# One hand-written list that orders all work of an attention and feed-forward block on eight cores

## The chip, the cores and the metric

The kernel runs on the 8 cores of one Trainium2 chip. Each core has its own TensorE (PE: matrix products), VectorE (DVE), ScalarE (ACT), GpSimd (POOL) and SyncE (SP, which here only issues transfers). Each engine works through its instructions in the order in which they were written and meets the others through semaphores. The metric is the time of one execution in microseconds (us), that of the slowest core. Lower is better.

## What is computed

A layer of a transformer with float32 inputs: 4 batches of 2048 tokens, 256 channels, 16 heads of 16 channels each, and a feed-forward of 1024 hidden units with binarised weights. Cut to what matters:

```python
xn = layernorm(x)
q, k, v = xn @ Wq + bq, xn @ Wk + bk, xn @ Wv + bv          # split in 16 heads
energy = q @ k.T + bias_table[clip(i - j + N - 1, 0, 498)]   # per head
att = softmax(energy / (sqrt(256) * clip(temperature, 0.1, 10)))
attention = (att @ v) @ Wp + bp
bw = mean(abs(w), axis=1) * sign(w)                          # for w1 and w2
ffn = gelu(xn @ bw1.T + b1) @ bw2.T + b2
out = x + attention + ffn
```

## The kernel before

**Tiling.** Two cores share a batch; each has 1024 of its 2048 tokens as queries, in two chunks of 512 (QCHUNKS), and all 2048 as keys, in four chunks (CHUNKS). A pair of one head and one query chunk is a round: 16 heads by 2 chunks are 32 rounds. The queries' energies are computed twice in each round. The first time it is for the softmax's maximum: 16 units (`max_unit`, L506), each one product of 128 queries by 512 keys into one of three PSUM banks, which DVE reduces along the keys (`reduce_unit`, L926; in every second round four of the 16 also add the position bias, L923). The second time the energies come out turned, 128 keys by 512 queries (`scores`, L527, with the bias by L535 in four tiles of every second round), two tiles into one of two ring slots of two banks each, and ACT takes a slot with one exponential over 128x1024 (`exponentials`, L725): 8 of these per round. Four groups of products with the values follow (`times_v`, L551, a "quad" of four key tiles, float32). The sixteen partial rows are then copied (L732, ACT), split in a high and a low float16 half (`split_att`, POOL L1049 and L1118), summed by a product (`sum_att`, L561), divided (L948, L950, DVE), and POOL adds the value bias (`add_bv`, L1170).

**The maximum's way back.** After the 16th unit DVE takes the peak (`take_peak`, L931), POOL splits it (L1144 to L1146), PE turns it (`turn_peak`, L568), DVE copies it (L938) and SP sends it with two small transfers (L401) to the rows of `q_stack` that `scores` of that round reads.

**Operands** are split in a high and a low float16 part, so that products run on float16 with float32's accuracy. At the start the largest weight and bias must be known (`largest`, DVE L853 to L863, after seven loads on one semaphore, `w_loaded`), then spread over the partitions by PE (`spread_bound`, L453), turned into a power of two (`inverse`, L868 to L876) and applied to the weights (`w_part`, ACT L685; `split_w`, DVE L908). The tokens are normalised by ACT (L678), turned by PE (L446) and split by ACT and DVE (L691, L833). Then come six early projections for the first 8 heads (`early_qk`, L462), eight value projections (`values`, L484) and six late projections for the other 8 heads (`late_qk`, in the ring).

**Feed-forward.** `hidden` makes two hidden tiles of 512 tokens (L590, L591) in a ring slot, ACT applies Gelu (L761), POOL splits them in three operations (`split_hidden`, L1152, L1049, L1154). `ffn_out` (L601, L602) makes 128 tokens of output with 16 products in one of the three banks of the maxima, and DVE scales it (`take_y`, L976). `add_base` (POOL, L1160) adds it to the input.

**What sets the order.** `schedule()` gives each piece a due time on a scale on which two maxima are one unit of time (`EXP_LAG`, `TURN_LAG`, `PV_LAG` and the like), sorts them, and all engines walk through the same sorted list `STEPS` and take their own parts of it. The preparation stands before the list, written out by hand for each engine. Both hidden pairs of a group have nearly one due time, so they stand side by side. The output of the second chunk's feed-forward has its due time after the last maximum.

## Time and profile before

| | |
|---|---|
| median of 3 runs | 466.94 us (466.81 to 467.39) |
| profiled execution | 467.0 us, slowest core (core 3) 464.9 us from first to last instruction |
| all cores | 461.7 to 464.9 us, mean granted TensorE clock 0.993 to 0.996 |
| busy share of PE, DVE, ACT, POOL | 91%, 82%, 76%, 43% |
| matrix products | 2924 |

The span of the profile leaves 2.1 us of the execution's time outside. A window row gives, for a stretch of the span, how many us of it each engine was busy. PE's share must be read with care: a product's record runs until its result is out, while the next one is already streaming, and two products that use different halves of the array's rows run at the same time. A PE that shows 98% can have room.

### The profile page before, as it was taken

The page shows a single profiled execution, that of the slowest core. Times are in us where ns is not written, and L with a number is a line of the kernel's source. Part 1 is how long each engine was busy: PE and PEld are TensorE (multiplying, and loading weights), DVE is VectorE, ACT ScalarE, POOL GpSimd, SP SyncE. Part 2 cuts the span into 40 slices and gives each one's busy share as a digit, 9 for nine tenths or more (in the row PEclk, how much of TensorE's full clock was granted, in tenths as well). Part 3 has the DMA queues.
Part 4 walks back from the last instruction along what each step waited for, and adds up shares of the span by engine and source line. Part 5 has one row for each costly group of instructions (what it writes and reads, how often), then busy time and mean ns, then how long its engine had stood idle before and what let it go on. Part 6 is the DMA issues. An engine that isn't in the chain of part 4 may idle for free.

```text
span 464.9 us, 8367 instructions; the slowest of 8 cores (461.7 to 464.9 us)
## 1 busy us (share of the span) xinstructions
PE 421.3 (91%) x2924; PEld 136.6 (29%) x2924; DVE 379.9 (82%) x818; ACT 352.5 (76%) x377; POOL 202.0 (43%) x288
## 2 busy tenths in 40 slices
PE   1176998999999999999999999999999999999996
PEld 1132642222222222243223222222222222223534
DVE  1777778999996996968996987999999999999123
ACT  3276658888888989846888989888788888888480
POOL 8237176322222484856222584872222222223252
...
GB/s 159 223 100 86 62 48 88 82 38 77 67 49 93 25 37 78 34 71 12 85 31 92 24 43 73 35 81 37 79 39 76 62 56 91 24 2 2 0 1 90
DMA packets 26777, 28.51 MB, mean 61 GB/s; under 512 B 5376, under 2 KB 19456, under 8 KB 26736
## 3 DMA queue, kind: packets, MB, share of 16 engines
...
## 4 chain that ended last, share of the span: by engine, by line
PE 51%; DVE 36%; ACT 5%; issue 4%; DMA 2%; SPq 1%; ACTq 0%
DVE peaks L926 30%; PE ps L551 14%; PE ps L506 13%; PE ps L527 5%; PE ps L462 4%; ACT exps L725 3%; PE ps L484 3%; PE ps L535 2%; DMA bqk_col<-in_bk 2%; PE ps L601 2%; PE ps L621 2%; PE ps L590 2%; PE ps L602 2%; PE ps L591 1%; PE ps L561 1%
## 5 line engine op out<-in xcount | busy, mean ns | idle before, releaser
L725 ACT ACTIVATE exps<-ps,exp_scale 128x1024 f32<-128x1024 f32 x256 | 272.2, 1113 | 61.6 <-PE ps L527 47.0
L926 DVE TENSOR_REDUCE peaks<-ps 128x1 f32<-128x512 f32 x448 | 282.0, 680 | 17.8 <-PE ps L506 17.6
L506 PE MATMUL ps<-k_stack,q_stack 48*128 48x512 f16 x512 | 163.9, 386 | 7.0 <-DVE peaks L926 3.1
L527 PE MATMUL ps<-q_stack,k_stack 50*128 50x512 f16 x512 | 137.9, 381 | 4.5 <-ACT exps L725 2.3
L551 PE MATMUL ps<-exps,v_ones 128*32 128x512 f32 x1024 | 136.4, 605 | 0.0
L1144 POOL TENSOR_SCALAR peak_rest<-peak 128x4 f32<-128x4 f32 x32 | 7.1, 222 | 196.0 <-DVE peak L931 196.0
L506 PEld LDWEIGHTS ps<-k_stack,q_stack 48*128 48x128 f16 x512 | 41.2, 93 | 169.0 <-DVE peaks L926 135.9
L923 DVE CUSTOM_DVE_ANT_0 ps<-ps,bias_max 128x512 f32<-128x512 f32 x64 | 43.5, 702 | 16.4 <-PE ps L506 14.8
L1049 POOL TENSOR_TENSOR early<-early,zero_col 128x512 f16<-128x512 f32 x32 | 33.3, 1040 | 11.4 <-DVE x_in L950 7.7
L1118 POOL TENSOR_TENSOR early<-early 128x512 f16<-128x512 f32 x32 | 37.0, 1158 | 2.5
L527 PEld LDWEIGHTS ps<-q_stack,k_stack 50*128 50x128 f16 x512 | 27.7, 94 | 15.3 <-ACT exps L725 8.5
L551 PEld LDWEIGHTS ps<-exps,v_ones 128*32 128x32 f32 x1024 | 20.1, 108 | 30.4 <-issue 28.2
L732 ACT ACTIVATE early<-ps 128x512 f32<-128x512 f32 x32 | 19.2, 600 | 3.4 <-PE ps L551 3.4
L1154 POOL TENSOR_TENSOR hid_parts<-early,hid_parts 128x512 f16<-128x512 f32 x16 | 18.5, 1158 | 1.3
L1099 POOL TENSOR_TENSOR k_part<-qk_val,k_part 128x512 f16<-128x512 f32 x8 | 9.7, 1218 | 20.9 <-DVE k_part L842 19.0
L446 PE MATMUL ps<-ident,early 128*128 128x128 f32 x32 | 6.0, 351 | 13.1 <-ACT early L678 13.1
L1049 POOL TENSOR_TENSOR hid_parts<-early,zero_col 128x512 f16<-128x512 f32 x16 | 16.6, 1040 | 1.3
L1152 POOL TENSOR_TENSOR early<-early,hid_inverse 128x512 f32<-128x512 f32 x16 | 16.6, 1040 | 0.0
L561 PEld LDWEIGHTS ps<-fold,early 128*128 128x128 f16 x256 | 8.5, 96 | 26.1 <-DVE peaks L926 24.3
L535 PE MATMUL ps<-bias_exp,flip 128*128 128x128 f16 (+1 forms) x128 | 16.1, 248 | 0.0
L601 PE MATMUL ps<-sign,hid_parts 128*128 128x256 bf16 x64 | 14.5, 273 | 0.9 <-DVE peaks L923 0.8
L602 PE MATMUL ps<-sign,hid_parts 128*128 128x256 bf16 x64 | 14.4, 273 | 0.0
...
## 6 DMA issues: line engine op xcount, KB each, us to landing
...
bias_exp<-bias_dram SPq DMA_DIRECT2D x16, 256.0 KB, 4.4
...
```

Of the source, the lines that this page charges most:

```text
L506: pe.matmul(ps[:, max_slot(place), :], q_stack[rows, n % SLOTS, queries], k_stack[rows, n % SLOTS, pair * CHUNK:(pair + 1) * CHUNK], start ...
L527: last = pe.matmul(ps[:, bank + half, :], k_stack[rows, n % SLOTS, i * P:(i + 1) * P], q_stack[rows, n % SLOTS, c * CHUNK:(c + 1) * CHUNK] ...
L535: last = pe.matmul(ps[:, bank + half, 0:width], flip16[:, :], bias_exp[:, n % 2, 2 * half + part, 2 * P - width:2 * P], start=False, stop= ...
L551: last = pe.matmul(ps[g * VCOLS:(g + 1) * VCOLS, ATT_BANK, :], v_ones[:, key_tile, n, :], exps[:, tile % RING, :], start=quad == 0, stop=q ...
L601: pe.matmul(dst, hid_high[:, m, cols], sign2[:, m, :], start=m == 0, stop=False)
L602: last = pe.matmul(dst, hid_low[:, m, cols], sign2[:, m, :], start=False, stop=m == HT - 1)
L725: act.activation(exps[:, at:at + len(tiles), :], ps[:, bank:bank + len(tiles), :], ACT.Exp, scale=exp_scale[:, 0:1]).then_inc(ring_taken, 1)
L732: act.activation(att, ps[:, ATT_BANK, :], ACT.Copy).then_inc(att_copied, 1)
L923: dve.tensor_tensor_reduce(out=src, in0=src, in1=near, scale=1.0, scalar=-3.0e38, op0=ALU.add, op1=ALU.max, accum_out=into).then_inc(unit_ ...
L926: dve.tensor_reduce(into, src, AX.X, ALU.max).then_inc(unit_done, 1)
L1049: return pool.tensor_tensor(to, what, zero_col[:, 0:1].to_broadcast([P, what.shape[1]]), ALU.add)
L1118: pool.tensor_tensor(att_parts[:, 1, :], att, att_parts[:, 0, :], ALU.subtract).then_inc(att_split, 1)
```

## The change

- **One list.** `schedule()` now reads a string `ORDER` of some 1,300 letters, each letter one piece of work, with the preparation in it too. A line of the string holds the 16 maxima (`m`) of one round, except the first, which holds the preparation. All engines walk through it as before.
- **Smaller pieces.** A hidden tile (`H`), half an output tile of the feed-forward (`y`), half a value projection (`v`), half a late projection (`l`), one normalised tile (`n`), one turned tile (`t`), one of three steps of `split_hidden` (`h`) is now a piece of its own. `att_split` (`d`), POOL's split of the attention rows, has its own place instead of following the copy.
- **Feed-forward output through the ring**: `ffn_out` takes a ring slot, ACT copies it to `y_val`, POOL multiplies by the row `alpha2`. DVE's `take_y` is gone. All eight output tiles stand before the last maximum.
- **Value bias as a row**: since the softmax's weights sum to one, the value bias adds bv @ Wp to each output row. It is computed once (two products in `alphas`, and POOL's `widen_bv`) and added to `b2_row`. `add_bv` (32 times on POOL) is gone, and the turn of the output waits for DVE's division.
- **Preparation**: the table, the two biases (as rows, turned by PE instead of loaded column by column) and the temperature are loaded on ACT's queue; each weight has its own semaphore; the value weights have their own power of two; the load of the second token chunk stands ahead of the value weights; `w1`, `w2` and the rows are loaded later, at their places in the list. PE begins with 24 products of 128x128 whose result is not used (`warm`). Three banks instead of four serve the projections.
- **The last round**: ACT's copy of the attention rows writes the high half directly, and DVE, not POOL, makes the low half.

```diff
-        steps += [(made + 0.1, "att", h), (made + (SUM_LAG if h < ROUNDS - QCHUNKS else END_SUM_LAG), "sum", h)]
...
-                special.append((at + 2 * SPAN * group - 4 + 0.1 * i, "hidden", f, (m, m + 1)))
...
-        out_at = at + 3 * SPAN + 5 if f == 0 else SPAN * ROUNDS + 1.2
+ORDER = """
+B0Mr1Wn2nGntMtt3rW4ntnMtnijnzi5jnrttptGipwWwinnnZeKeE6eejjMttnuEtfpfteQriWijnjneFwntnqtttEifFijj&eqeeEfeFFeqUEfFeq
+mEmvmm%vvfsmmqmvvmmvmomFvvmmmqvvm%smkv
...
+mXkPSXmXmmPaTXmmXmPmXmPmmXmXPXmmPdammXkXSPPTXXOXOXdXPXPaSXdXPXPSXXOPPJadJSJJ
+"""
...
+    for letter in "".join(ORDER.split()):
+        kind, *args = ITEMS[letter][count[letter]]
...
-            sp.dma_start(w_qkv[:, 1], weight(wk)).then_inc(w_loaded, 16)
-            sp.dma_start(w_qkv[:, 0], weight(wq)).then_inc(w_loaded, 16)
-            sp.dma_start(w_qkv[:, 2], weight(wv)).then_inc(w_loaded, 16)
-            sp.dma_start(scale[:, :], row_on_all(temperature)).then_inc(w_loaded, 16)
-            sp.dma_start(tab_in, tab).then_inc(w_loaded, 16)
-            sp.dma_start(bqk_col[:, 0, :], bq.rearrange("(k p) -> p k", p=P),
-                         allow_slow_non_contiguous=True).then_inc(w_loaded, 16)
-            sp.dma_start(bqk_col[:, 1, :], bk.rearrange("(k p) -> p k", p=P),
-                         allow_slow_non_contiguous=True).then_inc(w_loaded, 16)
...
+            sp.dma_start(w_qkv[:, 1], weight(wk)).then_inc(w_loaded[0], 16)
+            sp.dma_start(w_qkv[:, 0], weight(wq)).then_inc(w_loaded[1], 16)
+            load_x(CHUNK_ORDER[1])
+            sp.dma_start(w_qkv[:, 2], weight(wv)).then_inc(wv_loaded, 16)
...
+            act.dma_start(tab_in, tab).then_inc(small_loaded, 16)
+            act.dma_start(bqk_rows[0:KT, :], bq.rearrange("(k p) -> k p", p=P)).then_inc(small_loaded, 16)
+            act.dma_start(bqk_rows[KT:2 * KT, :], bk.rearrange("(k p) -> k p", p=P)).then_inc(small_loaded, 16)
+            act.dma_start(scale[:, :], row_on_all(temperature)).then_inc(temperature_loaded, 16)
...
+            def take_y(place, f, t):
+
+                act.wait_ge(ring_ready, place + 1)
...
+                act.activation(y_val[:, t, :], ps[:, RING_BANKS[place % 2], 0:EMB], ACT.Copy).then_inc(ring_taken, 1)
...
-            def add_bv(h):
-                n, c = head_round(h)
...
+                link(pool.tensor_tensor(b2_row[:, :], b2_row[:, :], bv_row[:, :], ALU.add))
...
+            def split_last_att():
+
+                h = ROUNDS - 1
+                dve.wait_ge(att_copied, h + 1)
+                dve.wait_ge(unit_done, SUM_DONE[h - 1])
+                dve.tensor_tensor(att_parts[:, 1, :], ps[:, ATT_BANK, :], att_parts[:, 0, :],
+                                  ALU.subtract).then_inc(att_split, 1)
```

**DVE at the start.** BN_STATS and BN_AGGR are the moments of a chunk, `ends` the largest values. Before, from its first work on:

```order
L816 BN_STATS stats<-x_in 128x6 x4
L819 BN_AGGR moments<-stats 128x2 x4
L825 RECIPROCAL rstd<-std 128x4
L826 SCALAR_TENSOR_TENSOR shift<-moments,rstd 128x4
L853 TENSOR_REDUCE ends<-early 128x1
L854 TENSOR_REDUCE ends<-early 128x1
L855 TENSOR_REDUCE ends<-bqk_col 128x1
L856 TENSOR_REDUCE ends<-exps 16x1
```

Now:

```order
L956 TENSOR_REDUCE ends<-bqk_rows 4x1
L957 TENSOR_REDUCE ends<-exps 16x1
L958 SCALAR_TENSOR_TENSOR ends<-ends 128x1
L960 SCALAR_TENSOR_TENSOR ends<-ends 128x1
L962 TENSOR_SCALAR exps<-ident,ends 128x128
L925 BN_STATS stats<-x_in 128x6 x4
L928 BN_AGGR moments<-stats 128x2 x4
L967 TENSOR_REDUCE ends<-early 128x1
L934 RECIPROCAL rstd<-std 128x4
L935 SCALAR_TENSOR_TENSOR shift<-moments,rstd 128x4
L967 TENSOR_REDUCE ends<-early 128x1
```

The biases and the table come first, each weight is taken by itself, and the value weights (L854 before) moved behind the third chunk's moments.

**ACT around the first Gelu**: exponentials of two tiles, the copies of the attention rows (`early<-ps`) and Gelu. Before:

```order
L725 ACTIVATE exps<-ps,exp_scale 128x1024 x4
L761 ACT_TABLE_LOAD
L761 ACTIVATE early<-ps,b_col,gelu_scale 128x512 x4
L725 ACT_TABLE_LOAD
L725 ACTIVATE exps<-ps,exp_scale 128x1024 x4
```

Now:

```order
L858 ACT_TABLE_LOAD
L858 ACTIVATE early<-ps,b_col,gelu_scale 128x512 x2
L827 ACTIVATE early<-ps 128x512
L858 ACTIVATE early<-ps,b_col,gelu_scale 128x512 x2
L817 ACT_TABLE_LOAD
L817 ACTIVATE exps<-ps,exp_scale 128x1024 x9
L827 ACTIVATE early<-ps 128x512
L817 ACTIVATE exps<-ps,exp_scale 128x1024
L858 ACT_TABLE_LOAD
L858 ACTIVATE early<-ps,b_col,gelu_scale 128x512 x2
L817 ACT_TABLE_LOAD
```

Gelu stood in four groups of four and now stands in two of four and four of two, so table loads go from 10 to 14 in the whole kernel.

**PE at the end**, after the last exponential's scores: L551 and L634 are the products with the values, L621 and L719 the output projection, L561 and L644 the sum, L610 (before) and L708 the turn of the output. Before:

```order
L551 MATMUL ps<-exps,v_ones 32x512 x4
L621 MATMUL ps<-wproj,xt_high 128x256 x6
L561 MATMUL ps<-fold,early 128x32 x8
L621 MATMUL ps<-wproj,xt_high 128x256 x4
L610 MATMUL ps<-ident,x_in 128x128 x4
L621 MATMUL ps<-wproj,xt_high 128x256 x4
```

Now:

```order
L634 MATMUL ps<-exps,v_ones 32x512 x8
L719 MATMUL ps<-wproj,xt_high 128x256 x4
L644 MATMUL ps<-fold,early 128x32 x8
L719 MATMUL ps<-wproj,xt_high 128x256 x8
L708 MATMUL ps<-ident,x_in 128x128 x4
L719 MATMUL ps<-wproj,xt_high 128x256 x4
```

One pair of projections more stands between the last values and the turn.

## Rows read from the trace of the kernel before

**Rows 1.** The page: busy time by engine, then the chain that ended last, by line.
```profile
PE 421.3 (91%) x2924; PEld 136.6 (29%) x2924; DVE 379.9 (82%) x818; ACT 352.5 (76%) x377; POOL 202.0 (43%) x288
...
DVE peaks L926 30%; PE ps L551 14%; PE ps L506 13%; PE ps L527 5%; PE ps L462 4%; ACT exps L725 3%; PE ps L484 3%; PE ps L535 2%; DMA bqk_col<-in_bk 2%; PE ps L601 2%; PE ps L621 2%; PE ps L590 2%; PE ps L602 2%; PE ps L591 1%; PE ps L561 1%
```

**Rows 2.** Windows cut at the rounds: start:end, length, busy time by engine (instructions), clock, DMA.
```profile
40.40:60.00 19.60, 16.18 (x116) 10.28 (x117) 13.62 (x25) 13.15 (x13) 8.24 (x9) 0.91 0.45 87
60.00:96.70 36.70, 33.70 (x207) 11.04 (x210) 31.72 (x64) 27.78 (x33) 18.90 (x20) 1.00 0.29 63
96.70:118.60 21.90, 21.46 (x159) 5.48 (x162) 21.20 (x45) 18.08 (x19) 6.17 (x12) 1.00 0.28 61
...
140.50:166.60 26.10, 25.00 (x174) 6.89 (x175) 21.45 (x45) 23.31 (x25) 12.26 (x18) 1.00 0.25 52
...
192.80:222.60 29.80, 28.52 (x222) 11.28 (x225) 23.35 (x49) 18.28 (x19) 17.38 (x21) 1.00 0.24 45
...
296.80:428.80 132.00, 129.52 (x942) 33.11 (x941) 127.81 (x266) 109.10 (x110) 43.57 (x79) 1.00 0.26 51
428.80:452.80 24.00, 23.79 (x201) 11.58 (x198) 5.53 (x15) 16.10 (x17) 10.60 (x12) 1.00 0.01 2
452.80:464.90 12.10, 7.55 (x44) 5.80 (x40) 3.93 (x7) 0.60 (x1) 2.51 (x3) 0.96 0.25 87
```

**Rows 3.** PE in a plain round, in order of time: start, us, engine, line, tiles.
```profile
113.49 1.06 PE L551 MATMUL ps<-exps,v_ones 128*32 128x512 f32 x8
114.49 0.39 PE L506 MATMUL ps<-k_stack,q_stack 48*128 48x512 f16 x1
...
115.66 0.39 PE L506 MATMUL ps<-k_stack,q_stack 48*128 48x512 f16 x1
115.98 1.07 PE L551 MATMUL ps<-exps,v_ones 128*32 128x512 f32 x8
```

**Rows 4.** The start, in order of time, all engines; in brackets idle time before.
```profile
1.76 0.47 SPq L348 DMA_DIRECT2D early<-in_wq  x1
...
4.15 1.40 DVE L816 BATCH_NORM_STATS2 stats<-x_in 128x6 f32<-128x256 f32 x4 [3.25 <-DMA x_in<-in_x]
...
14.06 1.22 DVE L853 TENSOR_REDUCE ends<-early 128x1 f32<-128x1024 f32 x1 [7.35 <-DMA bqk_col<-in_bk]
...
22.79 0.14 DVE L876 TENSOR_SCALAR w_inverse<-w_inverse 128x1 f32<-128x1 f32 x1
...
26.14 0.61 PE L462 MATMUL ps<-xt_high,w_high 128*128 128x512 f16 x1 [1.91 <-DVE w_low L908]
...
40.36 0.39 PE L506 MATMUL ps<-k_stack,q_stack 48*128 48x512 f16 x2 [0.28 <-DMA k_stack<-k_part]
```

**Rows 5.** Transfers by line: KB each, us from issue to landing.
```profile
early<-in_wq SPq DMA_DIRECT2D x1, 256.0 KB, 5.4
```

**Rows 6.** ACT around the first hidden tiles, in order of time.
```profile
147.17 1.28 ACT L761 ACT_TABLE_LOAD   x1
...
152.06 1.28 ACT L725 ACT_TABLE_LOAD   x1
153.36 4.13 ACT L725 ACTIVATE exps<-ps,exp_scale 128x1024 f32<-128x1024 f32 x4
```

**Rows 7.** DVE in the same stretch.
```profile
150.91 0.70 DVE L923 CUSTOM_DVE_ANT_0 ps<-ps,bias_max 128x512 f32<-128x512 f32 x1 [3.50 <-PE ps L506]
```

**Rows 8.** The page's groups: POOL's longest step; columns: busy, mean ns, idle before.
```profile
L1144 POOL TENSOR_SCALAR peak_rest<-peak 128x4 f32<-128x4 f32 x32 | 7.1, 222 | 196.0 <-DVE peak L931 196.0
...
L1154 POOL TENSOR_TENSOR hid_parts<-early,hid_parts 128x512 f16<-128x512 f32 x16 | 18.5, 1158 | 1.3
```

**Rows 9.** The end, in order of time.
```profile
444.74 6.20 ACT L725 ACTIVATE exps<-ps,exp_scale 128x1024 f32<-128x1024 f32 x6
...
453.56 1.04 POOL L1049 TENSOR_TENSOR early<-early,zero_col 128x512 f16<-128x512 f32 x1 [3.69 <-ACT early L732]
...
456.39 1.99 PE L621 MATMUL ps<-wproj,xt_high 128*128 128x256 f32 x8
```

671 lines of the change are left out of this document (383 added, 288 removed).

## The prediction

> **What bounds the kernel now.** Read the busy shares first [rows 1]: PE 91%, DVE 82%, ACT 76%. That points to PE, but the chain names DVE's maxima (30%) ahead of everything, so the shares don't settle it. The windows cut at the rounds do [rows 2]. A plain pair of rounds takes 21.90 us, or 10.95 each, and DVE is busy for 21.20 of them (97%). The last six pairs before 428.8 run at the same pace (132.0 / 12 = 11.0). Whether PE could go faster is read inside a round: from one quad of value products (L551) to the next but one quarter of a round later lie 2.49 us [rows 3]. The quad itself holds PE for 1.00 (113.49 to 114.49). Before the next quad come four maxima units and two pairs of scores, of which the last unit starts at 115.66 only after a wait for DVE; half-height products run side by side, and I charge these six 1.2, a choice. So PE needs about 2.2 of 2.49, or with the sum and the turn (0.3 each) 9.4 of 10.95. A plain round is bound by DVE, with some 1.5 us of room on PE.
>
> The rest of the time lies in four places. The first maximum starts at 40.36 [rows 4]. The first rounds have holes: from 40.4 to 96.7 DVE is busy 45.3 of 56.3 us [rows 2]; four peaks (64 maxima) are taken by then. From 96.7 to 428.8 stand 14 pairs in 332.1 us. Nine are plain; four pairs with a group of hidden tiles take 26.1 to 26.2, the one with the first chunk's output 29.8. Against 14 x 21.9 = 306.6 that is 25.5 us too much. During a hidden group PE runs four tiles in one piece and DVE stands still for 3.50 us [rows 7]. The last part, from the last maximum to the end, is 24.0 + 12.1 = 36.1 us, in which DVE works 9.5 [rows 2]. The sum: 40.4 + 56.3 + 332.1 + 36.1 = 464.9, the span; the execution adds 2.1 (467.0), and it stands 0.06 above the median of 466.94.
>
> **Part 1, to the first maximum: 40.4 becomes 33.5.** DVE waits until 14.06 for the bias load, a column of single elements, though the query weights landed at 1.76 + 5.4 = 7.2 [rows 4, 5]. Now biases and table come as rows on another queue. From there I walk DVE's new order with old durations: moments of the first chunk cannot start before 4.15; small maxima 1.5, moments 1.8, two weights 0.7 each, three small ones: the bound is ready at 9.8. Moments of the second chunk 1.8, inverse 0.7: 12.4, against 22.9 before [rows 4]. Then ACT is late: it has four more normalised tiles (0.52 each) and two high halves (0.53) in front of the first weight part, and the third chunk's moments stand in front of its square root, so that part ends near 17.2 and PE's first projection starts near 19.1, 7 us before 26.14. Of 10.4 us won at the inverse 3.4 are lost again. From the first projection to the first maximum it was 14.2 us, mostly splits on POOL and transfers in single file; the projections are in halves now, but POOL's bias split (5.4 us) stands ahead of all of them. I keep 14.4. The first load of the value weights, the later rows and `w1`, `w2` lie beside this. Bounds: 27 (nothing lost after the inverse: 40.4 - 10.4 = 30, and 3 more by halves) and 40.4 (no gain, if all loads share the same time).
>
> **The queue of ACT.** Before, one semaphore waited for seven loads of one queue, and the last of them, two columns of biases, sets the start [rows 4]. The Trainium skill ("DMA: Bandwidth & Descriptors", section "Issuing engines are not separate DMA queues") says that transfers issued by different engines run on the same 16 DMA engines and that a second issuer saves only issue time. By that rule the small loads would still share the stretch with the tokens; no run here shows it yet. If they landed with the query weights at 7.2 instead of at 4.1, DVE would do the moments meanwhile blocked behind them (its order has the small maxima first), and the inverse would come 3.1 later: a rival below.
>
> **Part 2, four rounds: 56.3 becomes 45.5.** The first line of the list mixes 16 maxima with 11 half value projections (six 256-column products, 0.75 with the change of operand) and reaches PE's 11 us; I take 12.0. The next three lines have 16 maxima each and 9 to 10 us of PE work, so DVE's pace holds: 3 x 10.95, and 0.6 for the fill. The late projections, which left holes before, are in halves. The 64th maximum is taken at 33.5 + 45.5 = 79.0 (97 before).
>
> **Part 3, 28 rounds: 332.1 becomes 329.2.** The floor is DVE, 28 x 10.95 = 306.6; DVE's `take_y` (8 x 0.3) goes, 4 us of the work is too small to count. On PE I charge each line of the list: a quad 1.0, a pair of scores 0.28, a unit 0.16, a hidden tile or half output tile 0.97, sum and turn 0.3, the position bias 0.9 in every second line, the alphas 2.6. The second chunk's output, 8 halves, is now in these lines. Where a line comes to more than 10.95, the excess counts: 3.4 us in the line with four hidden tiles and the alphas, 2.8 and 2.3 in two with output tiles and six quads, 1.0 to 1.8 in five, 0.5 to 0.9 in the others: 18.6 together. The old way of a burst (3.9 us of PE work for four tiles cost 4.2) is what the small pieces avoid: DVE has three banks, 1.9 us of maxima, in front of it. To that I add 4.0 for waits of PE at the turn of the peaks: `k` to `T` are 2 or 3 maxima apart in 15 of 31 rounds (5 before), and the split between them takes POOL 0.6 [rows 8] after DVE's 0.2, so PE stands still for about 0.3 each time.
>
> ACT gets 4 more table loads of 1.28 (14 for 10), 8 copies of 0.4, and loses nothing; it had 3.8 us of idle time in a plain pair, and more now that it needs 8 x 1.04 of 10.95. It is cover enough on average. [rows 6] show a load taking 1.28 with the next exponential starting 0.02 after it. The Trainium skill ("ScalarE: Activation LUTs", section "Table sets: the hidden batching unit" and "What ACT_TABLE_LOAD costs") tells to batch calls by set and gives 2.66 us a switch, with a drain of 1.38; the row here disagrees, and by the page's figure the four loads would be 10.6 us of ACT and not 5.1. `add_bv` (POOL, 0.3 x 32) was hidden and counts nothing; that the turn no longer waits for it saves 0.3 once.
>
> **Part 4, from the last maximum: 36.1 becomes 28.8.** Of the first 24.0 us some 7.9 went to the second chunk's output (the first one's price), and ACT worked 16.1. What is left after the last maximum in the list is 13 exponentials, 8 quads, 3 sums, 3 turns: ACT 13 x 1.03 (6.20 for 6 [rows 9]) + 0.6 = 14.0, PE 15.5 by the same charges. I take 16.5. The last 12.1: POOL's 1.04 and its 1.16 are replaced by DVE's 0.7 from PSUM, but PE has six projections (0.95 each) between the last quad and the last turn where it had five: 12.3.
>
> **The sum**: 33.5 + 45.5 + 329.2 + 28.8 = 437.0, and 2.1 outside: **439.1 us**, 5.9% less. The last maximum falls at 408 (428.8).
>
> **The rivals.**
> (a) All small pieces hide under DVE. For it: room of 1.5 us a round is 42 us, the added PE work some 46. Then part 3 is 306.6 + 2: 439 - 20.6 = 418.
> (b) PE's pieces cost what bursts cost. For it: both engines need about the same total, and an in-order PE waits for ring slots as well as banks. Part 3 is then 306.6 + 25.5 + 7.9 (the second output, at the first one's price) = 340, 11 more: 450; with ACT's table loads at their full 5 on the path, 455.
> (c) The start wins little: small loads land late, or the stack's transfers decide. Part 1 is 3 to 7 us longer: 442 to 446; with (b), 453 to 461.
> (d) Slower. The list is rigid, and POOL's pieces (up to 1.16 [rows 8]) can stand in front of the peak's split. If PE then waits for the whole way at `T`, 0.2 + 0.6 + 1.16 + 0.5 = 2.5 us, DVE's banks cover 1.4 and 1.1 are lost in each of 28 rounds: 31 more, 470. It decides from 1.0 us a round (28 us of gain over 28 rounds). Against it: before, POOL's steps stood there too, in 4 of 14 pairs.
> (e) The list doesn't do what it says, because waits outside it (transfers of the stacks, two slots of the ring) set the pace as before and only the ends gain: part 3 stays 332 + 7.9: 450, one more way to (b).
>
> **Chances.** Forecast (430 to 446) 0.50, (a) 0.13, (b) with (e) 0.20, (c) alone or with (b) 0.09, (d) 0.06, about no change 0.02. The range should leave out 2 in 10: (d), half of (a), and the upper end of (b) with (c) go, so 420 to 456. A difference of 0.2% is about what a measurement of this kernel can tell. Faster by more 0.92, within 0.01, slower 0.07.
>
> **What would show it.** Part 1: `w_inverse` near 12.4, first projection near 19, first L589 row near 33.5. Part 2: the fourth peak at 79. Part 3: rounds of 10.95 where the list has no `H` and `y`, no idle time of DVE above 2 us, DVE busy at least 93% between 79 and 408. Part 4: 13 exponentials in at most 17 us, 12 more us to the end. The forecast is wrong if rounds without extra work take 12 us (a wait of PE at the peak's turn or the ring would be named), or if the first maximum comes at 38.

## The result, and the profile after

| | before | after |
|---|---|---|
| median | 467.16 us (466.81 to 468.08, 4 runs) | 436.32 us (434.71 to 437.98, 4 runs) |
| ratio | | 0.935 (95% interval 0.9325 to 0.9382) |
| profiled execution, slowest core's span | 467.0, 464.9 | 436.3, 434.4 (core 4; all cores 427.9 to 434.4) |

The forecast was 439.1, with a sum of four parts. The total came out 2.8 us lower, but two parts missed by 7.5 and 10.3 us in opposite directions. One execution of e7 (487.3 us) and one of the kernel before (494.86) had the cores of one die at a lower clock and are left out of the ratios and of e7's median.

The page of the kernel after: busy time by engine, then the chain that ended last.

```profile
PE 403.1 (93%) x2955; PEld 138.1 (32%) x2955; DVE 375.6 (86%) x813; ACT 355.3 (82%) x390; POOL 197.2 (45%) x259
...
PE 72%; DVE 13%; ACT 4%; DMA 4%; issue 3%; POOL 1%; SPq 1%; ACTq 0%; POOLq 0%; DVEq 0%
PE ps L634 24%; PE ps L589 18%; PE ps L610 11%; DVE peaks L1045 8%; DMA k_stack<-k_part 3%; PE ps L540 3%; ACT exps L817 3%; PE ps L566 3%; PE ps L618 3%; PE ps L698 2%; PE ps L719 2%; PE ps L644 2%; PE ps L699 2%; PE ps L682 1%; PE ps L683
```

Beside [rows 1]: DVE's maxima fell from 30% of the chain to 8%, and the products with the values (L634, L551 before) rose from 14% to 24%. A transfer to `k_stack` is in the chain with 3%.

Windows of the kernel after, cut at the first maximum, the fourth peak and the last maximum (start:end, length, busy time by engine, clock, transfers).

```profile
40.98:90.45 49.47, 47.49 (x288) 18.82 (x288) 43.81 (x83) 36.62 (x40) 13.23 (x18) 0.92 0.23 45
90.45:406.74 316.29, 311.89 (x2419) 96.20 (x2411) 298.00 (x621) 284.64 (x300) 154.40 (x203) 0.99 0.30 60
406.74:434.40 27.66, 22.14 (x163) 11.15 (x159) 8.35 (x19) 13.52 (x15) 4.97 (x7) 1.00 0.11 39
```

In the list the fourth peak now stands 4 maxima behind the 64th, so 4 x 0.66 = 2.6 us belong to the middle part: the 64th maximum is taken at 87.8.

| part | before | forecast | after | miss |
|---|---|---|---|---|
| 1, to the first maximum | 40.4 | 33.5 | 41.0 | +7.5 |
| 2, 64 maxima | 56.3 | 45.5 | 46.8 | +1.3 |
| 3, to the last maximum | 332.1 | 329.2 | 318.9 | -10.3 |
| 4, to the end | 36.1 | 28.8 | 27.7 | -1.1 |

**The start**, where [rows 4] stood before. In order of time, core 4; in brackets idle time before.

```profile
6.23 0.28 DVE L956 TENSOR_REDUCE ends<-bqk_rows 4x1 f32<-4x128 f32 x1 [5.30 <-DMA bqk_rows<-in_bk]
...
14.17 0.15 DVE L990 TENSOR_SCALAR w_inverse<-qk_scale 128x1 f32<-128x1 f32 x1
...
20.52 0.61 PE L540 MATMUL ps<-xt_high,w_high 128*128 128x512 f16 x1 [0.47 <-DVE w_low L1027]
...
32.63 0.38 ACTq L873 DMA_DIRECT2D hid_parts<-in_w2t  x1
...
33.03 0.58 SPq L392 DMA_DIRECT2D k_stack<-k_part  x1
...
33.65 1.37 SPq L393 DMA_DIRECT2D k_stack<-k_part  x1
...
40.98 0.61 PE L589 MATMUL ps<-k_stack,q_stack 48*128 48x512 f16 x2 [5.02 <-DMA k_stack<-k_part]
```

The inverse is ready at 14.2 (22.8 before) and the first projection starts at 20.5 (26.1). Then 5.0 us are lost in front of the first maximum, which starts where it did before. Core 4 is the worst here: on the eight cores this wait is 0 to 5.0 us, 3.3 in the mean. The same view by transfers (KB each, us from issue to landing), up to 42 us:

```profile
hid_parts<-in_w2t ACTq DMA_DIRECT2D x1, 1024.0 KB, 7.9
...
k_stack<-k_part SPq DMA_DIRECT2D x4, 16.0 KB, 5.6
```

The load of `w2` was issued 0.4 us ahead of the first of the transfers for which the first maximum waits.

**Later.** PE works through the alphas in one block, and DVE (2.26 us) and ACT (2.49) wait behind it; a second late transfer comes at 290, and PE's clock falls after the pause.

```profile
134.94 1.84 PE L668 MATMUL ps<-all_ones,hid_parts 128*128 128x1 f32 x16
...
138.10 0.69 DVE L1045 TENSOR_REDUCE peaks<-ps 128x1 f32<-128x512 f32 x1 [2.26 <-PE ps L589]
...
277.75 0.39 SPq L432 DMA_DIRECT2D bias_max<-bias_dram  x1
...
290.32 0.39 PE L589 MATMUL ps<-k_stack,q_stack 48*128 48x512 f16 x1 [2.55 <-DMA k_stack<-k_part]
```

```profile
288.00:290.00 2.00, 0.00 (x0) 0.00 (x0) 0.24 (x1) 0.92 (x1) 0.00 (x0) 1.00 0.46 92
...
292.00:294.00 2.00, 2.00 (x13) 0.20 (x8) 1.96 (x4) 1.62 (x2) 0.41 (x2) 0.50 0.91 134
```

Those two are DVE's only idle times above 2 us between 90 and 407. The turn of the peak waits for nothing (last number, idle before, from the groups of that stretch):

```profile
L651 PE MATMUL ps<-ident,peak_parts 128*8 128x128 f16 x28 | 6.1, 219 | 0.0
```

### The profile page after: what moved, and what is told of

The parts are those of the page before. It is cut to its first block, busy times and chain, and to the rows that moved or that the text cites. A ratio compares the mean times of both kernels' runs of the same rounds, so it can differ in the third digit from the quotient of the medians.

```text
span 434.4 us, 8410 instructions; the slowest of 8 cores (427.9 to 434.4 us)
## 1 busy us (share of the span) xinstructions
PE 403.1 (93%) x2955; PEld 138.1 (32%) x2955; DVE 375.6 (86%) x813; ACT 355.3 (82%) x390; POOL 197.2 (45%) x259
## 4 chain that ended last, share of the span: by engine, by line
PE 72%; DVE 13%; ACT 4%; DMA 4%; issue 3%; POOL 1%; SPq 1%; ACTq 0%; POOLq 0%; DVEq 0%
PE ps L634 24%; PE ps L589 18%; PE ps L610 11%; DVE peaks L1045 8%; DMA k_stack<-k_part 3%; PE ps L540 3%; ACT exps L817 3%; PE ps L566 3%; PE ps L618 3%; PE ps L698 2%; PE ps L719 2%; PE ps L644 2%; PE ps L699 2%; PE ps L682 1%; PE ps L683 1%
## 5 line engine op out<-in xcount | busy, mean ns | idle before, releaser
L589 PE MATMUL ps<-k_stack,q_stack 48*128 48x512 f16 x512 | 136.4, 388 | 10.5 <-DMA k_stack<-k_part 7.6
L634 PE MATMUL ps<-exps,v_ones 128*32 128x512 f32 x1024 | 137.6, 610 | 0.3 <-ACT exps L817 0.2
L610 PE MATMUL ps<-q_stack,k_stack 50*128 50x512 f16 x512 | 112.0, 383 | 1.3 <-ACT exps L817 1.2
L589 PEld LDWEIGHTS ps<-k_stack,q_stack 48*128 48x128 f16 x512 | 36.6, 93 | 130.6 <-DVE peaks L1045 87.8
L1168 POOL TENSOR_TENSOR early<-early,zero_col 128x512 f16<-128x512 f32 x31 | 32.2, 1038 | 54.6 <-DVE x_in L1069 32.4
L1237 POOL TENSOR_TENSOR early<-early 128x512 f16<-128x512 f32 x31 | 35.9, 1158 | 2.4
L610 PEld LDWEIGHTS ps<-q_stack,k_stack 50*128 50x128 f16 x512 | 26.1, 94 | 34.0 <-ACT exps L817 24.6
L634 PEld LDWEIGHTS ps<-exps,v_ones 128*32 128x32 f32 x1024 | 20.5, 108 | 40.6 <-issue 35.9
L1218 POOL TENSOR_TENSOR k_part<-qk_val,k_part 128x512 f16<-128x512 f32 x8 | 9.2, 1155 | 27.2 <-ACT k_part L788 18.8
L827 ACT ACTIVATE early<-ps 128x512 f32<-128x512 f32 (+1 forms) x32 | 19.1, 598 | 1.8 <-PE ps L634 1.2
L644 PEld LDWEIGHTS ps<-fold,early 128*128 128x128 f16 x256 | 9.0, 96 | 15.4 <-DVE peaks L1045 11.7
L805 ACT ACTIVATE v_ones<-ps 128x512 f32<-128x512 f32 x8 | 4.5, 590 | 11.0 <-PE ps L566 11.0
```

The costliest lines, as they stand in the source:

```text
L589: pe.matmul(ps[:, max_slot(place), :], q_stack[rows, n % SLOTS, queries], k_stack[rows, n % SLOTS, pair * CHUNK:(pair + 1) * CHUNK], start ...
L610: last = pe.matmul(ps[:, bank + half, :], k_stack[rows, n % SLOTS, i * P:(i + 1) * P], q_stack[rows, n % SLOTS, c * CHUNK:(c + 1) * CHUNK] ...
L634: last = pe.matmul(ps[g * VCOLS:(g + 1) * VCOLS, ATT_BANK, :], v_ones[:, key_tile, n, :], exps[:, tile % RING, :], start=quad == 0, stop=q ...
L827: act.activation(to, ps[:, ATT_BANK, :], ACT.Copy).then_inc(att_copied, 1)
L1168: return pool.tensor_tensor(to, what, zero_col[:, 0:1].to_broadcast([P, what.shape[1]]), ALU.add)
L1237: pool.tensor_tensor(att_parts[:, 1, :], att, att_parts[:, 0, :], ALU.subtract).then_inc(att_split, 1)
```

## The experiments

All times are medians, each with its ratio to the kernel before on the same chip. Since one execution's slowest core hides a lot, I also read DVE's peaks on every core. The table has means over the eight cores of one profiled execution. The last column says for how many us between the 4th and the last peak the granted clock was 0.50.

| kernel | median, ratio | 4th peak | last peak | from there to the end | at clock 0.50 |
|---|---|---|---|---|---|
| before | 467.16 | 95.1 | 426.5 | 36.5 | 0.0 |
| after | 436.32, 0.935 | 89.0 | 403.1 | 27.6 | 1.7 |
| e1 | 437.01, 0.937 | 90.5 | 405.0 | 27.6 | 1.7 |
| e2 | 450.99, 0.969 | 87.0 | 403.2 | 41.0 | 12.8 |
| e3 | 456.61, 0.978 | 88.0 | 423.8 | 27.6 | 18.8 |
| e4 | 487.03, 1.043 | 95.7 | 437.2 | 39.9 | 8.1 |
| e5 | 433.67, 0.929 | 87.1 | 400.3 | 27.6 | 0.9 |
| e6 | 435.35, 0.932 | 87.8 | 402.3 | 27.6 | 2.1 |
| e7 | 439.26, 0.941 | 88.9 | 405.0 | 27.6 | 4.7 |
| e8 | 438.24, 0.939 | 89.2 | 406.1 | 27.9 | 3.4 |
| e9 | 433.11, 0.928 | 85.8 | 400.1 | 27.6 | 1.7 |
| e10 | 430.58, 0.923 | 83.9 | 397.6 | 27.6 | 1.7 |
| e11 | 453.47, 0.973 | 90.7 | 419.6 | 27.7 | 1.3 |
| e12 | 433.77, 0.928 | 84.5 | 399.1 | 27.6 | 2.6 |

e2 and e3 start exactly as the kernel after does, and their 4th peaks lie 1 to 2 us from its own: a mean of this table is good to about 2 us at the 4th peak.

The clock column matters for the middle. From the sixth line of maxima on the same line takes the same time on every core to a few hundredths where the clock is 1.00, apart from the 22nd and the one behind it, where the late transfer at 290 falls. Where the clock was 0.50, it takes longer: the line with the alphas in the kernel after takes 14.1 us on five cores and 15.7 on the three that had the lower clock in it. Over all such lines of e2, e3 and e7, a microsecond at 0.50 costs 0.4 to 0.5 us. So below I also give the price at full clock: each line is taken from the cores whose clock was 1.00 in it, and the lines are added up.

### What the order is worth: e3, e2 and e4

```diff
-mkXPmXm#mXP&TmXmmAmcmXPXmmHHhm%amHmhmHhm
+mkXPmXm#mXP&TmXmmAmcmXPXmmHHHHhm%ammhmhm
...
-mXmPmmhhXPmmkXSd#ymmyTmXmXmPmXmPamXmXmP
+mXmPmmhhXPmmkXSd#mmyyTmXmXmPmXmPamXmXmP
```

> The kernel after, with the hidden tiles put back side by side in four groups of four (HHHH) and the two halves of each output tile side by side; everything else stands where it stood (two groups need some POOL steps pulled ahead of them). Theory (small pieces are what saves the middle): DVE stands still for about 3.5 us at each group of four and for about 1 at each pair of output halves, as in the kernel before, so the rounds with hidden tiles and outputs grow by 10 to 16 us together: 445 to 451. Rival (a burst costs what its pieces cost, since PE's total is the limit there): 435 to 439, table loads 4 or 6 fewer without effect.

Measured: 456.61, 20.3 us more than the kernel after, above the 10 to 16 that the theory gave. All of it lies between the 4th and the last peak (335.8 us in the means, 314.1 after). DVE in that kernel, in two places:

```profile
139.42 0.69 DVE L1045 TENSOR_REDUCE peaks<-ps 128x1 f32<-128x512 f32 x1 [3.33 <-PE ps L589]
...
242.47 0.70 DVE L1042 CUSTOM_DVE_ANT_0 ps<-ps,bias_max 128x512 f32<-128x512 f32 x1 [2.71 <-PE ps L589]
```

```profile
166.80:173.60 6.80, 6.31 (x28) 0.96 (x27) 4.07 (x9) 4.67 (x5) 0.89 (x1) 0.50 0.64 172
```

The same pieces with the same total work cost 20 us when they stand side by side. Not all of that is the price of bursts. The clock in this kernel was at 0.50 for 18.8 us of the middle (above, core 0), 1.7 in the kernel after. At full clock the bursts cost 14.7 us, which is inside the theory's 10 to 16, and the lower clock takes the other 7.0 of the 21.7 between the two peaks. The kernel before has bursts too and no lower clock in its middle, so bursts alone do not bring it; what does is not shown. DVE's empty banks are not the whole mechanism either: in the 11th line, the dearest (4.75 us more at full clock), PE waited 1.82 us for ACT's Gelu to free a ring slot. The 14.7 us are about half of what the change wins, and they exclude rival (b), that pieces cost what bursts cost.

```diff
-mhdmXkmXPmmXmymmySmaXm%XmPmmXdmXTmXm
+mhdmXkmXPmmXmmmSmaXm%XmPmmXdmXTmXm
...
-mXkPSXmXmmPaTXmmXmPmXmPmmXmXPXmmPdammXkXSPPTXXOXOXdXPXPaSXdXPXPSXXOPPJadJSJJ
+mXkPSXmXmmPaTXmmXmPmXmPmmXmXPXmmPdammXkXSPPTyyXXyyOXyyOXyydXPbXPaSXdXPXPSXXOPPJadJSJJ
```

> The kernel after, with the second chunk's feed-forward output (8 y and the second b) moved from the lines of rounds 24 to 27 behind the last maximum, where the kernel before had it. It prices that one move. Theory (PE's room in the middle lines hides most of it, the tail has no cover): the tail from the last maximum to the end grows from 27.7 by 8 x 0.97 = 7.8 us of PE work less some 1 that lies in PE's waits there, and the middle gets 1 to 3 shorter: 440 to 443. Rival (the move is neutral, as PE is the limit in both places): 435 to 438, with the middle shorter by 6 to 8.

Measured: 450.99, 8 us above the expectation. The last peak did not move (403.2 for 403.1), but the eight halves were not free in the middle: the clock hides their price. Without them seven of the eight cores had 13.7 to 17.1 us at 0.50 between the 4th and the last peak. Core 3, at 1.00 all the way, took 310.4 us from one to the other, and the four such cores of the kernel after 312.7 to 313.3. Added up line by line at full clock, the halves cost 2.4 us in the middle, as the theory had it (1 to 3). Cores 0 and 3 of this run in the same stretch:

```profile
317.00:324.00 7.00, 6.72 (x36) 1.25 (x36) 5.19 (x12) 4.16 (x4) 2.19 (x2) 0.53 0.32 63
```

```profile
317.00:324.00 7.00, 6.89 (x51) 1.60 (x55) 6.57 (x16) 5.62 (x6) 2.32 (x3) 1.00 0.42 69
```

Why the clock fell there is open: on core 0 PE waited at most 0.7 us at a time from 285 to 345 us.

The tail grew by 13.4 us. That is more than the halves' 7.4 us of products. PE in the tail, then POOL:

```profile
429.33 0.37 PE L644 MATMUL ps<-fold,early 128*128 128x32 f16 x8 [4.25 <-POOL early L1237]
```

```profile
424.61 2.34 POOL L1286 TENSOR_TENSOR x_in<-x_in,b_row 128x1024 f32<-128x1024 f32 x1
426.91 1.04 POOL L1168 TENSOR_TENSOR early<-early,zero_col 128x512 f16<-128x512 f32 x1
```

POOL adds the output in three steps of 2.4 (`b`), and the split for which PE's sum waits stands behind them. From 430 to 436 the clock was 0.53 (6.8 us at 0.50 in the tail in the mean of the cores, 0.3 after).

```diff
-mPkmmXmPamXXmmPTSXmXmmPmhmXXmPdmmXmP
+XkmPhhhhhhadSmXmmXmPTmXmmXmPmXmmXmPm#Xmm
...
-mmPkmmaXmXPmmXmXTmXmmPXmmXmPmmXP&da%k
+XkmPadSmXmmXmPTmXmmXmPmXmmXmPm#Xmm
```

> The kernel after in all its engine programs (output through the ring, bias as a row, preparation, last split on DVE) and with its own first two lines of the list, but from the second round of maxima on the pieces stand in the order that the kernel before's due times give: hidden tiles in groups of four, the second chunk's output behind the last maximum, the copy of the attention rows and its split side by side, the peak's turn 5 maxima behind the peak; signs, magnitudes, alphas and rows keep about the places of the kernel after. Theory (the order is the gain of the middle and of the tail): the middle goes back to 325 to 333, the tail to 33 to 36, so 455 to 463. Rival (the edits themselves, take_y and add_bv gone and the smaller last part, are the gain, whatever the order): 437 to 443.

Measured: 487.03, slower than the kernel before and 24 us above the theory's range. From the 16th to the last peak, where neither it nor the kernel before has output tiles, it runs at the old pace to a tenth: 183.6 us in both, and about 181 on six cores of the kernel after, which has the second output in there. The 4th peak is back at 95.7 (95.1 before), so the edits alone win nothing there. Of its 14.1 us above the kernel before (means of the spans) 10 come from my own placing of two pieces between the 4th and the 16th peak: the alphas, which wait for POOL's wide row, and the load of the rows, which stands ahead of a peak's rows on SP. Another 3.4 are the output tiles in the tail.

```profile
134.03 0.61 PE L611 MATMUL ps<-q_stack,k_stack 50*128 50x512 f16 x2 [3.88 <-DMA q_stack<-peak_rows]
```

So the order carries the gain of the middle, and the edits without it carry none there: from the 16th peak on. Before that peak the two misplaced pieces cover what the edits might be worth.

### Where the start's gain went: e1, e5, e9

```diff
-B0Mr1Wn2nGntMtt3rW4ntnMtnijnzi5jnrttptGipwWwinnnZeKeE6eejjMttnuEtfpfteQriWijnjneFwntnqtttEifFijj&eqeeEfeFFeqUEfFeq
-mEmvmm%vvfsmmqmvvmmvmomFvvmmmqvvm%smkv
-mmvvTmmvmmvmmvmm#mXlmmlmmXm
+B0Mr1Wn2nGntMtt3rW4ntnMtnijnzi5jnrttptGipwWwinnnZeKeE6eejjMttnuEtfpfteQriWijnjneFwntnqtttEifFijj&eqeeEfeFFeqEfFeq
+mEmvmm%vvfsmmqmvvmmvmomFvvmmmqUvvm%mkv
+mmvvTmmvmmvmmvmm#mXslmmlmmXm
```

> The kernel after, with the load of w2 (U in the list) moved from ahead of the first maximum into the first line of maxima, behind the last load_first, and the Sign and Abs of w2 (second s) moved one line further down. In the kernel after the 16 KB transfers of the third early projection's rows to k_stack took 5.6 us to land beside the 1 MB of w2, and DVE's first maximum waited 5.0 for them, at 40.98 on the slowest core. Theory (contention of w2 with the first stack transfers): the k_stack transfers land in about 2 us, the first maximum starts at 36 to 37.5, and 2.5 to 4.5 us are won at the end: 432 to 434. Rival 1 (the transfers are late for another reason, such as the chain of splits before them, or their descriptors): the first maximum stays at 40 to 41 and the time at 436 within 1. Rival 2 (the start is won but given back, since the 1 MB now collides with the second group of transfers and the first peak's rows): first maximum at 36 to 37.5 but the fourth peak still near 90, time 435 to 437.

Measured: 437.01, no gain. The cause is confirmed (with this load alone moved, the four 16 KB transfers to `k_stack` shown above land in a median of 1.8 to 3.1 us on the eight cores, 2.6 to 5.9 after) and its removal paid nothing: the first maximum comes at 35.4 to 38.4 on the eight cores (35.3 to 42.5 after), with waits of at most 1.0, but the 4th peak is where it was. PE and ACT of its slowest core:

```profile
37.90 0.39 PE L589 MATMUL ps<-k_stack,q_stack 48*128 48x512 f16 x2 [0.48 <-DMA k_stack<-k_part]
...
63.06 0.60 PE L610 MATMUL ps<-q_stack,k_stack 50*128 50x512 f16 x2 [2.55 <-ACT k_part L788]
```

```profile
58.01 1.90 ACT L848 ACTIVATE sign<-hid_parts 128x2048 bf16<-128x2048 f32 x1
59.94 1.91 ACT L850 ACTIVATE hid_parts<-hid_parts 128x2048 f32<-128x2048 f32 x1
```

By moving the load I had to move Sign and Abs of `w2` (3.8 us of ACT) to a place where PE waits for ACT.

```diff
+mEmvmm%vvfsmmqmvvmmvmomUFvvmmmq#vvm%mkv
+mmvvTmsmvmmvmmvmmmXlmmlmmXm
```

> The kernel after with three places of the list changed in the first two lines of maxima: the load of w2 behind the ninth maximum (as in the first experiment, a little earlier), the loads of the second stack slot (first #) in the first line instead of behind the ninth maximum of the second, and Sign and Abs of w2 (second s) between the first turn and the first exponential. In the first experiment the first maximum came at 35.4 to 38.4 instead of 35.3 to 42.5, and all of it was lost again between 58 and 63 us: PE waited 2.55 for ACT, which had Sign and Abs of w2 (3.8 us) in front of its copy, and about 1 for the second slot's transfers, of which SP issues 16 at 0.6 us each. Theory (these two were what gave the gain back): the second round takes 11 to 12 us instead of 15.5, the fourth peak comes near 85 to 86 instead of 90, and the time is 431 to 433. Rival (PE's own work in the first four lines sets that stretch, so what is won before it waits inside it): fourth peak at 88 to 90, time 435 to 437.

Measured: 433.67 (ratio 0.9265 to 0.9313), faster than the kernel after, by 2.7, and 0.7 above the theory's range. On five of eight cores the 4th peak comes by 86.7. On the slowest the collision has only moved: `w2` now shares the engines with the next rows of the stack.

```profile
55.73 0.61 PE L589 MATMUL ps<-k_stack,q_stack 48*128 48x512 f16 x2 [4.84 <-DMA q_stack<-q_part]
```

```profile
52.00:56.00 4.00, 0.27 (x2) 0.11 (x2) 0.00 (x0) 0.00 (x0) 0.39 (x2) 0.86 1.08 243
56.00:60.00 4.00, 4.00 (x19) 2.09 (x18) 1.78 (x4) 2.24 (x2) 0.00 (x0) 0.50 0.34 94
```

So the load has to go where nothing waits for a transfer, and the transfer share names that place: next to nothing from 14 to 18 us in the kernel after.

```diff
-B0Mr1Wn2nGntMtt3rW4ntnMtnijnzi5jnrttptGipwWwinnnZeKeE6eejjMttnuEtfpfteQriWijnjneFwntnqtttEifFijj&eqeeEfeFFeqUEfFeq
+B0Mr1Wn2nGntMtt3ruUW4ntnMtnijnzi5jnrttptGipwWwinnnZeKeE6eejjMttnEtfpfteQriWijnjneFwntnqtttEifFijj&eqeeEfeFFeqEfFeq
```

> The kernel after with one change: the loads of w1 and w2 (u and U in the list, 1 MB each) stand behind the second root, at 14 us, instead of at 23.5 and 32.6. In the kernel after, the transfers' share is 0.01 and 0.02 in the windows 14 to 16 and 16 to 18 and at most 0.36 until 22, and 0.6 to 1.0 from 26 to 41, where the first rows of the stacks must pass. Theory (the stacks' first transfers are slowed by whatever else is on the transfer engines): both loads have landed by 27, the first maximum comes at 34.5 to 38 on every core with a wait of at most 1, nothing is lost later since nothing else is moved, and the time is 431 to 433. Rival 1 (given back, as in the two experiments with the load behind the first maxima): 435 to 437. Rival 2 (the 2 MB delay the bias stores or the value weights at 14 to 24): first maximum at 38 to 41, 436 or more.

Measured: 433.11 (0.9263 to 0.93), 3.2 better than after, at the upper end of the expectation. The same transfers to `k_stack` as above now take 2.7 us, and the first maximum waits at most 1.0:

```profile
k_stack<-k_part SPq DMA_DIRECT2D x4, 16.0 KB, 2.7
```

On the three cores whose inverse comes at 16.9 the first maximum is at 37.2 to 39.5, for the reason of the next run.

### A wait of DVE for POOL: e6

In the kernel after, cores 0 and 3 have the inverse at 16.88 and the others at about 14.2. DVE of core 0, POOL's two memsets (5.11 to 7.76 and 7.82 to 10.47, within 0.1 us on every core), then DVE of core 4:

```profile
8.09 2.46 DVE L962 TENSOR_SCALAR exps<-ident,ends 128x128 f32<-128x128 f32 x1
```

```profile
5.11 5.36 POOL L1191 MEMSET k_stack<- 32x3072 f16 x2
```

```profile
7.52 0.32 DVE L962 TENSOR_SCALAR exps<-ident,ends 128x128 f32<-128x128 f32 x1
```

```diff
-                    pool.memset(k_stack[HALF * half + 32:HALF * half + 64, :, :], ONE).then_inc(consts_ok, 1)
+                    for s in range(SLOTS):
+                        last = pool.memset(k_stack[HALF * half + 32:HALF * half + 64, s, :], ONE)
+                    last.then_inc(consts_ok, 1)
```

> The kernel after, with POOL's two memsets of 32x3072 in k_stack (2.65 us each, 5.11 to 10.47) written as six of 32x1024. In the kernel after, the inverse is ready at 14.17 on six cores and at 16.88 on the two others; on those two DVE's TENSOR_SCALAR of 128x128 was issued at 8.09, when the second memset had just begun, and took 2.46 us, to the memset's end, where on the others it was issued at 7.52, before the second memset, and took 0.32. Theory (DVE's operation waits for POOL's memset instruction to end): with six short memsets the operation takes at most 1.2 us, the inverse is ready by 15.3 on every core, and the time falls by 0 to 1.5 since only some cores gain: 435 to 436.5. Rival (the long time has another cause, such as the clock or the stores of that core): it is still 2.46 us on some cores and the inverse at 16.9 there; time 436.3 within 0.8.

Measured: the operation takes 0.36 to 1.14 us, the inverse is ready at 14.2 or 15.2 on every core, as the theory has it. The time, 435.35 (0.9283 to 0.9355), is not distinguishable from the kernel after's: the waits for the late `k_stack` rows (2.4 to 4.8 us) still follow. The lengths fit the theory on every core of the kernel after. Core 0 issued the operation at 8.09 and core 3 at 8.25, and they ended at 10.55 and 10.56, just behind the second memset's 10.47; core 2 issued it at 6.77 and ended at 7.85, just behind the first one's 7.76. Without a memset the same form takes 0.29 to 0.35. The Trainium skill ("GPSIMD Engine Reference", section "8. Key points") says that GpSimd shares its SBUF interfaces with VectorE, with contention for instructions in a 2-port mode or with two SBUF inputs. The trace agrees that there is contention: DVE waited for the end of a memset instruction, up to 2.1 us, while its reductions in the same stretch went on. Which mode the operation ran in no run shows.

### Small pieces have a limit: e7, and the cost of `add_bv`: e8

```diff
-mkXPmXm#mXP&TmXmmAmcmXPXmmHHhm%amHmhmHhm
+mkXPmXm#mXP&TmXmAmAmAmAcXPXmmHHhm%amHmhmHhm
```

> The kernel after, with alphas (PE, 22 products in one block, 134.4 to 137.7) cut in four pieces with maxima between them. In the kernel after, DVE stood still for 2.26 us behind that block and ACT for 2.49. Theory (any block of PE work longer than the three banks cover stops DVE, and the stop reaches the end because DVE sets the pace): the stop of 2.26 goes, the time falls by 1.5 to 2.3: 434 to 435. Rival (PE is the limit of that line anyway, four hidden tiles follow in it, and the time is only moved): 436 within 0.6.

Measured: 439.26 (0.9382 to 0.943). The theory fell; it is slower, by 2.0 us in the means between the 4th and the last peak, though its interval touches that of the kernel after (0.9325 to 0.9382). At full clock the line with the alphas takes 15.2 us for 14.1, so 1.1 are the pieces and the rest is clock. ACT and DVE there:

```profile
142.92 0.38 ACT L844 ACTIVATE early<-ps 128x256 f32<-128x256 f32 x1 [4.43 <-PE ps L677]
```

```profile
141.20 0.70 DVE L1046 CUSTOM_DVE_ANT_0 ps<-ps,bias_max 128x512 f32<-128x512 f32 x1 [0.61 <-PE ps L589]
```

The alphas hold one of the two ring slots from their first product to the last. Spread over the maxima they hold it from 137.5 to 142.9, 5.4 us instead of 3.3, no exponential can follow meanwhile, and ACT stands still for 4.43 instead of 2.49. Of these 5.4 us 0.7 are clock: on this core the last four products of the alphas took 1.80 us, 1.11 in the kernel after.

```diff
+                pool.tensor_tensor(dst, dst, zero_col[:, 0:1, None].to_broadcast([P, TPC, HDIM]),
+                                   ALU.add).then_inc(o_ok, 1)
```

> The kernel after, with POOL's step of the kernel before after each division back (32 additions of 128x4x16, here of zeros, so that the output stays the same), and with the turns of the output waiting for it. It prices the part of the change that took add_bv away. Theory (POOL's step was hidden, 32 x 0.3 us at 45% busy): 436.5 to 437.5, the difference at the last turn alone. Rival (POOL's steps in front of the peak's split delay the turn, so each costs up to 0.3 in the rigid list): 439 to 446.

Measured: 438.24 (0.9356 to 0.9419), 1.9 more, between the two. The means show 2.8 between the 4th and the last peak and 0.3 in the tail, so it is a little more than a step at the end, but the intervals overlap with the kernel after's.

### How much room PE has: e11

```diff
+                for again in range(2 if u % 4 == 0 else 1):
+                    last = pe.matmul(ps[:, bank, :], q_stack[rows, n % SLOTS, queries],
```

> The kernel after with every fourth maximum's product done twice into the same bank (128 more products of 128x512, 0.215 us each, 0.86 in each round, 27.5 in all); the output stays the same. It measures PE's room in the middle of the kernel after, which the prediction took as 1.5 us in a plain round and as overdrawn in the rounds with hidden or output tiles. Theory (DVE sets the pace nearly everywhere and the small pieces are hidden behind it): the time grows by 0 to 8 us, 437 to 445. Rival (PE is the limit in the rounds with extra pieces, as the prediction charged): 10 of 28 rounds grow by the full 0.86 and the others by a little: 447 to 455. Second rival (PE is the limit everywhere): 462 to 464.

Measured: 453.47, 17.2 us for 27.5 us of products. The theory's 0 to 8 is refuted, the first rival's 447 to 455 holds. PE hides 0.3 of 0.86 us a round, no longer the 1.5 that I read from the kernel before. Its last peak comes 16.5 later in the mean.

The rival's range holds, but not its mechanism, which was the full 0.86 in ten rounds and a little in the others. From the fifth line of maxima to the 31st, 16 lines have no `H`, `y` or `A`; they take 11.1 us in the kernel after and 11.6 here (means of the cores). The 11 lines with such pieces take 11.6 and 12.1. Both kinds grow by 0.5, so PE has as little room in the plain lines as in the full ones. One limit of the test: the second product stands directly in front of a maximum that DVE may be waiting for, so it gives the price of PE work at that place.

### A version that is better than both: e10, and `warm`: e12

```diff
-mEmvmm%vvfsmmqmvvmmvmomFvvmmmqvvm%smkv
-mmvvTmmvmmvmmvmm#mXlmmlmmXm
+mEmvmm%vvfsmmqmvvmmvmomFvvmmmq#vvm%smkv
+mmvvTmmvmmvmmvmmmXlmmlmmXm
```

> The kernel after with the loads of w1 and w2 at 14 us as in the run beside it, the loads of the second stack slot in the first line of maxima, and POOL's two memsets in six pieces. Theory (each of the three takes a wait of its own off the slowest core: 5 us of transfers on the first stack rows, 1.5 to 2.7 of the inverse on cores where DVE met the memset, 1.4 at the second head's first maximum): the slowest core's fourth peak comes at 84 to 86 instead of 91, the time is 428 to 431. Rival (PE is the limit in the first lines, whatever comes earlier): 432 to 434, no better than the run beside it.

Measured: 430.58 (0.9203 to 0.9252), 5.7 us less than the kernel after, with disjoint intervals. The 4th peak comes at 81.7 to 85.5 on the eight cores (87.6 to 91.0 after), 5.1 us sooner in the mean. Beside e9, which has the first of the three edits alone, the other two together give 2.5 us (433.11 to 430.58, disjoint intervals); what each of them is worth in it was not measured. The slowest core of the profiled execution, 430.6 us, had 10.2 us at clock 0.50 in the middle; the four cores with none at all took 421.8 to 424.6.

> The kernel of the tenth run (loads at 14 us, second slot in the first line, memsets in pieces; 430.58 us) without warm, the 24 products at 3.9 us whose result is not used. It prices the one part of the change that the sum left at nothing. The first products that anything waits for come at 12 us, 5 us after these 24 have ended, and in the tenth run the slowest core has its first projection at 20.60 and its first maximum at 35.97. Theory (5 us of pause lie between, so warm changes nothing that counts): first projection at 20.6 to 21.6 on most cores, time 430.6 within 1. Rival (without them the clock of the first turns and projections is at its lower level for longer): products of 128x512 in the first projections start 0.43 apart instead of 0.215 for some us, first maximum 1 to 3 us later, 431.6 to 433.6.

Measured: 433.77 (0.9244 to 0.9318). The profiled execution doesn't show the rival's mechanism: the first projection starts at 20.6 or 21.6 and the first maximum at 35.4 to 37.8 (34.6 to 37.9 in e10). The time is 3.2 above e10's and the intervals overlap by a hair. The products of 128x512 in the first projections start 0.43 us apart in both kernels, 7 to 13 of them on a core with `warm` and 7 to 17 without; the next ones start 0.215 apart. (The clock column is no help there: from 20 to 26 us it says 1.00 for core 4 of the kernel after, whose products also start 0.43 apart until 25.) So `warm` does not bring these projections to the shorter distance, and at most a few of them gain by it. The 3 us lie elsewhere: the two slowest cores of e12 took 319.2 and 319.4 us between the 4th and the last peak, with 10.2 and 6.8 us at clock 0.50, and the six others 312.2 to 314.0. Whether `warm` is worth anything stays open.

## Why the prediction was right, and where it was wrong

**The bound.** "A plain round is bound by DVE, with some 1.5 us of room on PE" held for the kernel before: its order gives the same pace with the new code (e4). For the kernel after it was carried too far: e11 finds 0.3, in plain lines as in full ones. The forecast's own sign held all the same: the 16 lines without `H`, `y` or `A` take 11.1 us in the mean, where 10.95 was forecast and 12 would have spoken against it.

**Part 1, missed by 7.5: 33.5 forecast, 41.0 measured.** By the prediction's own test ("if the first maximum comes at 38") this step was wrong. Three terms:
- The inverse, 12.4 forecast, came at 14.2: the small loads landed at 6.2, not at 4.1. The sentence on the ACT queue pointed at this; the price named there for loads at 7.2 was 3.1, and 1.8 were lost. The Trainium skill ("DMA: Bandwidth & Descriptors", section "Issuing engines are not separate DMA queues") says that transfers issued by different engines run on the same 16 DMA engines. The trace agrees: the last bias row, 1 KB, was issued at 1.85 on ACT's queue and was waited for until 6.23, while the transfers' share was 0.67 and 0.94 (2 to 4 and 4 to 6 us), and SP's transfers to `k_stack` landed sooner once the load of `w2` on ACT's queue was moved (e1).
- From there the walk was right: 6.7 us to the first projection forecast, 6.35 measured.
- "Beside this" was the step that failed: "the first load of the value weights, the later rows and `w1`, `w2` lie beside this". `w2` does not; it costs 5.0 us of wait at the first maximum. Without it the 14.4 us from projection to maximum nearly hold (e1: 23.23 to 37.90 on its slowest core, 14.7, and 14.7 to 16.2 on the eight). Rival (c), "small loads land late, or the stack's transfers decide", is what happened, both of it, and with 7.5 us just above its 3 to 7.

**Part 2, 46.8 for 45.5.** Right within 1.3. e4 shows that the new code alone does not do it: with the old order from the second line on the 4th peak is as late as before.

**Part 3, missed by 10.3: 329.2 forecast, 318.9 measured.** Two terms of the sum were too large. The 4.0 for PE's waits at the peak's turn measured 0.0 in 28 turns. The excess of 18.6, charged line by line, measured 12.3 on the slowest core. Some 3 of these are the late transfer at 290 and the lower clock behind it, for which nothing in the sum stood: the four cores whose clock was 1.00 took 312.7 to 313.3 us for the 316.3 here. So charges of 18.6 us stand against some 9 us of real excess at full clock. A line of the list is no barrier, and e3 shows that the distance between the pieces weighs in their price. Over the whole stretch the same charges give PE 28 x 9.4 + 46 = 309 us against DVE's 306.6, and 316.3 for 28 rounds between the peaks is what stands there, with PE busy for 311.9 and DVE for 298.0 (94%; "at least 93%" was the test). That adding up over stretches is the better way fits e11, but no run tested it by itself. Rival (a), 308.6 for this part, was as close as the forecast.

**Part 4, 27.7 for 28.8.** Right, by its steps too: the last quad ends 15.1 after the last maximum (16.5 forecast), the rest takes 12.5 (12.3). The move of the second output was priced at 7.9 and is worth 13.4 in the tail (e2), since POOL's three steps and the clock come with it; the forecast of the tail itself did not need that term.

**ACT's table loads.** Four more, as forecast, each with no more than its own length:

```profile
145.74 1.28 ACT L817 ACT_TABLE_LOAD   x1
147.04 5.25 ACT L817 ACTIVATE exps<-ps,exp_scale 128x1024 f32<-128x1024 f32 x5
```

1.28 each and the next exponential 0.02 later, as in [rows 6]. The Trainium skill ("ScalarE: Activation LUTs", section "What ACT_TABLE_LOAD costs") gives 2.66 us for a switch, with a drain of 1.38; that drain did not appear here. No run takes the four loads away alone, so that they cost nothing on the path is argued from ACT's 82%.

**`add_bv`** was counted at nothing but 0.3 once; e8 gives 1.9 with overlapping intervals, of which 0.9 can be placed: the 11th line takes 11.95 us for 11.05. So it was small, but not nothing.

The total was close because +8.8 in the first two parts and -11.4 in the last two cancelled. That is luck in the total. The direction did not hang on it: the parts that missed were worth 8 and 10 of 31 us.

## What to carry to other kernels

Where two engines alternate through few buffers, the price of extra work depends on how long its pieces are, and not only on its sum (14.7 us here at full clock for the same products), unless the piece holds a shared buffer while it is spread (e7). Before two runs are compared, look at the time that each spent at the lower clock: it made the middle of e3 look 7 us dearer and that of e2 4.5 us dearer than their orders were. A large load belongs where the transfer share is near zero, and every small transfer that something waits for in its 8 us must be looked up, on all queues; moving it to another busy place only moves the wait (e1, e5, e9). When a front wins time, follow it to the next fixed point before counting it.

## What had not been expected

- 16 KB transfers took 5.6 us from issue to landing beside a 1 MB load of another queue (2.6 to 5.9 on the eight cores), and 1.8 to 3.1 with that load moved away (e1).
- A DVE operation of 0.32 us took 2.46 us while POOL's memset ran, on two of eight cores, by 0.6 us of difference in its start. It shifts those cores by 2.7 us: the operation ended when the memset did.
- After a pause of PE of 2.5 to 5 us the granted clock was at its lower level for a while (0.50 from 292 to 294; 0.50 from 56 to 60 in e5), so a late transfer costs more than its wait: where the wait at 290 was 2.6 us instead of 0.8, the 16 rounds around it took 184.6 instead of 181. But the lower clock also came without such a pause (e2, 0.53 from 317 to 324 on core 0), which stays unexplained.
